# High and low parts of the softmax rows interleaved and turned by one DMA, with GpSimd's second mask half tied to the low part

## The edit

The high and low parts lie side by side in one buffer each for the rows and for the turned blocks, so that one DMA transpose of 512 KB, issued once the low part is there, takes the place of two. L648 goes to the end of its step on VectorE, and the row sums, the residual additions and the statistics move to steps that have a L648 behind them or none. GpSimd waits, ahead of the second mask half of tile n, until L648 of chunk n - 6 has ended. The number of tiles turned by DMA can now differ by chunk, but all four values are 2, as before.

```diff
-        rows = [sb(f"rows_{h}", [P, ROW_RING, BY_DMA, CH], f16) for h in ("high", "low")]
-        pT = [sb(f"pT_{h}", [P, P_RING, TILES, BLOCKS, P], f16) for h in ("high", "low")]
+        rows = sb("rows", [P, ROW_RING, max(BY_DMA), 2, CH], f16)
+        pT = sb("pT", [P, P_RING, TILES, 2, BLOCKS, P], f16)
...
                 sp.wait_ge(row_high_ready, C + 1)
-                sp.dma_start(to[0], of[0], transpose=True).then_inc(dma_turned[C % P_RING], 16)
                 sp.wait_ge(row_low_ready, C + 1)
-                sp.dma_start(to[1], of[1], transpose=True).then_inc(dma_turned[C % P_RING], 16)
+                sp.dma_start(pT[:, C % P_RING, 0:D].rearrange("p t h b q -> p (t h b) q"),
+                             rows[:, C % ROW_RING, 0:D].rearrange("p t h c -> p (t h c)"),
+                             transpose=True).then_inc(dma_turned[C % P_RING], 16)
...
-                if r == 5 and g >= 2:
+                if r == 7 and g >= 2:
                     store(g - 2)
...
-                if r == 0 and g >= 2:
+                if r == 2 and g >= 2:
                     normalize(g - 2)
...
                 make_mask(2 * n)
+                wait(pool, row_low_ready, n - 5)
                 make_mask(2 * n + 1)
...
-                C, late = divmod(t + 7, 4)
-                if late == 0 and 0 <= C < N_TILES:
-                    split_rows_low(C)
                 if scored and pair % 2 == 1:
                     set_bias(pair // 2)
...
-                    if k == 3:
+                    if k == 5:
                         row_sums(U)
...
-                        finish(U // THIRDS, k)
+                if g is not None:
+                    if k == 9:
+                        add_residual(g, (0, 1))
+                    if k == 13:
+                        add_residual(g, (2, 3))
+                    if k in (10, 11, 14, 15):
+                        statistics(g, {10: 0, 11: 1, 14: 2, 15: 3}[k])
+                C, late = divmod(t + 7, 4)
+                if late == 0 and 0 <= C < N_TILES:
+                    split_rows_low(C)
```

More of the change, by code:

```diff
@@ L61, in build @@
     P_RING, ROW_RING, ADJ_RING, X_RING = 3, 3, 5, 3
-    BY_DMA = 2
-    BY_PE = TILES - BY_DMA
+    BY_DMA = (2, 2, 2, 2)
     BLOCKS = CH // P
-    AT_ONCE = BLOCKS // BY_PE
     HALF = COLS // 2
+    parts, part_of = [], []
+    for C in range(N_TILES):
+        at_once = BLOCKS // (TILES - BY_DMA[C % CHUNKS])
+        for b in range(0, BLOCKS, at_once):
+            part_of += [len(parts)] * at_once
+            parts.append((C, b, at_once, BY_DMA[C % CHUNKS]))
+    starts = {BLOCKS * C + b: n for n, (C, b, _, _) in enumerate(parts)}
     K_EDGES = (0, 12, 24, 36, 44, 48)
@@ L156, in build @@
         for t in range(FIRST, LAST):
-            turns += [("p", t // AT_ONCE)] * (0 <= t < TURNS and t % AT_ONCE == 0)
+            turns += [("p", starts[t])] if t in starts else []
             turns += [("o", o_at(t))] * (o_at(t) is not None)
@@ L207, in rows_are_turned @@
         def rows_are_turned(eng, C):
-            eng.wait_ge(dma_turned[C % P_RING], 32 * (C // P_RING + 1))
+            eng.wait_ge(dma_turned[C % P_RING], 16 * (C // P_RING + 1))
         block = ctx.enter_context(nc.Block())
@@ L232, in turn_rows @@
                 wait(sp, pv_done, BLOCKS * (C - P_RING + 1))
-                to = [pT[h][:, C % P_RING, 0:BY_DMA].rearrange("p t b q -> p (t b) q") for h in range(2)]
-                of = [rows[h][:, C % ROW_RING].rearrange("p t c -> p (t c)") for h in range(2)]
+                D = BY_DMA[C % CHUNKS]
                 sp.wait_ge(row_high_ready, C + 1)
-                sp.dma_start(to[0], of[0], transpose=True).then_inc(dma_turned[C % P_RING], 16)
                 sp.wait_ge(row_low_ready, C + 1)
-                sp.dma_start(to[1], of[1], transpose=True).then_inc(dma_turned[C % P_RING], 16)
+                sp.dma_start(pT[:, C % P_RING, 0:D].rearrange("p t h b q -> p (t h b) q"),
+                             rows[:, C % ROW_RING, 0:D].rearrange("p t h c -> p (t h c)"),
+                             transpose=True).then_inc(dma_turned[C % P_RING], 16)
             def store(g):
@@ L371, in turn_k, with turn_p @@
                 last.then_inc(turned, 1)
[L373 to L376, removed]
-                    pe.wait_ge(exp_done, TILES * (U + 1))
[L378 to L382, removed]
+            def turn_p(part):
+                C, first, at_once, D = parts[part]
+                U, j = divmod(C, CHUNKS)
+                b = take_bank("p", part)
+                if j == 0 and first == 0:
+                    pe.wait_ge(exp_done, TILES * (U + 1))
+                for i in range(TILES - D):
+                    for k in range(at_once):
+                        at, of = (i * at_once + k) * P, j * CH + (first + k) * P
+                        last = nc.tensor.transpose(b[:, at:at + P], scores[:, U % 2, D + i, of:of + P], ident[:])
                 last.then_inc(turned, 1)
@@ L413, in product @@
                 C, b = divmod(s, BLOCKS)
-                pe.wait_ge(low_ready, s // AT_ONCE + 1)
+                pe.wait_ge(low_ready, part_of[s] + 1)
                 if b == 0:
@@ L421, in product @@
                 n = U % THIRDS * STEPS + j
-                high, low = (pT[h][:, C % P_RING, :, b] for h in range(2))
+                high, low = (pT[:, C % P_RING, :, h, b] for h in range(2))
                 nc.tensor.matmul(O[:], v[0][:, n], high, start=(j == 0), stop=False)
@@ L437, in _ @@
             for t in range(FIRST, LAST):
-                if 0 <= t < TURNS and t % AT_ONCE == 0:
-                    turn_p(t // AT_ONCE)
+                if t in starts:
+                    turn_p(starts[t])
                 if o_at(t) is not None:
@@ L490, in shrinks, with split_high @@
                 nc.scalar.activation(shrink[:, U % 2], fall[:], ACT.Exp).then_inc(shrunk, 1)
[L492 to L497, removed]
+            def split_high(part):
+                C, b, at_once, D = parts[part]
+                act.wait_ge(turned, turn_of["p", part] + 1)
+                wait(act, pv_done, BLOCKS * (C - P_RING) + b + at_once)
+                nc.scalar.activation(pT[:, C % P_RING, D:TILES, 0, b:b + at_once].rearrange("p t b q -> p t (b q)"),
+                                     bank("p", part)[:, 0:(TILES - D) * at_once * P].rearrange("p (t c) -> p t c", t=TILES - D),
                                      ACT.Copy, scale=PROB_SHIFT).then_inc(high_ready, 1)
@@ L501, in split_rows_high @@
                 U, j = divmod(C, CHUNKS)
-                act.wait_ge(exp_done, TILES * U + BY_DMA)
+                D = BY_DMA[j]
+                act.wait_ge(exp_done, TILES * U + D)
                 if C >= ROW_RING:
                     rows_are_turned(act, C - ROW_RING)
-                nc.scalar.activation(rows[0][:, C % ROW_RING], scores[:, U % 2, 0:BY_DMA, j * CH:(j + 1) * CH],
+                nc.scalar.activation(rows[:, C % ROW_RING, 0:D, 0], scores[:, U % 2, 0:D, j * CH:(j + 1) * CH],
                                      ACT.Copy, scale=PROB_SHIFT).then_inc(row_high_ready, 1)
@@ L523, in _ @@
             for t in range(FIRST, LAST):
-                if 0 <= t < TURNS and t % AT_ONCE == 0:
-                    split_high(t // AT_ONCE)
+                if t in starts:
+                    split_high(starts[t])
                 if t % STEPS == 1 and 1 <= t // STEPS <= UNITS:
@@ L631, in set_fall, with split_low @@
                                                op0=ALU.mult, op1=ALU.subtract).then_inc(fall_ready, 1)
[L633 to L637, removed]
+            def split_low(part):
+                C, b, at_once, D = parts[part]
+                dve.wait_ge(high_ready, part + 1)
+                wait(dve, pv_done, BLOCKS * (C - P_RING) + b + at_once)
+                high, low = (pT[:, C % P_RING, D:TILES, h, b:b + at_once].rearrange("p t b q -> p t (b q)")
                              for h in range(2))
                 nc.vector.scalar_tensor_tensor(
-                    out=low, in0=bank("p", turn)[:, 0:BY_PE * AT_ONCE * P].rearrange("p (t c) -> p t c", t=BY_PE),
+                    out=low, in0=bank("p", part)[:, 0:(TILES - D) * at_once * P].rearrange("p (t c) -> p t c", t=TILES - D),
                     scalar=PROB_SHIFT, in1=high, op0=ALU.mult, op1=ALU.subtract).then_inc(low_ready, 1)
@@ L648, in split_rows_low @@
                 nc.vector.scalar_tensor_tensor(
-                    out=rows[1][:, C % ROW_RING], in0=scores[:, U % 2, 0:BY_DMA, j * CH:(j + 1) * CH], scalar=PROB_SHIFT,
-                    in1=rows[0][:, C % ROW_RING], op0=ALU.mult, op1=ALU.subtract).then_inc(row_low_ready, 1)
+                    out=rows[:, C % ROW_RING, 0:D, 1], in0=scores[:, U % 2, 0:D, j * CH:(j + 1) * CH], scalar=PROB_SHIFT,
+                    in1=rows[:, C % ROW_RING, 0:D, 0], op0=ALU.mult, op1=ALU.subtract).then_inc(row_low_ready, 1)
             def merge(U):
@@ L683, in reciprocal_sums, with add_residual @@
```

(30 more changed lines are left out.)

## The program it belongs to

```python
anchor_adj = jnp.einsum('md,de,ne->mn', xx_anchor, weight, input)
scores = jnp.where(adj > 0, anchor_adj, NEG_PAD)
atten = jax.nn.softmax(scores / TEMPERATURE, axis=1)
x = _layernorm(x + atten @ input, axis=-1)      # xx_anchor is x; adj is int32, 6144 x 6144
```

## Where the time went without the edit

| | |
|---|---|
| median of 3 runs | 1016.41 us (1016.34 to 1016.76) |
| profiled execution, its span | 1016.81 us, 1015.0 us |
| busy | PE 933.1 us (92%), DVE 943.0 (93%), ACT 648.0 (64%), POOL 781.9 (77%) |
| chain that ended last | PE 40%, DVE 30%, issue 20%, ACT 4%, POOL 3% |
| TensorE waiting for VectorE's use of the scores (L405 behind L614) | 34.0 us and 8.2 us |
| GpSimd's mask steps alone, at 509.77 and 510.90 us | L284 1.05 us, L282 1.04 us |
| the 144 L648: start of the first and of the last | 43.9 us, 994.2 us |
| L692 in the chain of waits, at 553.78 and at 561.37 us | 1.05 us, 0.34 us |
| landing of the transposes and of the adjacency loads, median | 5.8, 5.5 and 4.9 us |

### One profiled run, no edit

The page is one execution under the profiler, slowest core; times in us unless marked ns, Lnnn a source line. Parts: engine busy times, 40 slices in busy tenths (PEclk is TensorE's granted clock), DMA queues, the critical chain, the costliest instruction groups (busy, mean ns, idle before and its releaser), DMA issues.

```text
span 1015.0 us, 15863 instructions
## 1 busy us (share of the span) xinstructions
PE 933.1 (92%) x4926; PEld 503.6 (50%) x4926; DVE 943.0 (93%) x1641; ACT 648.0 (64%) x827; POOL 781.9 (77%) x699
## 2 busy tenths in 40 slices
PE   3789998998998998999999999899899899899996
PEld 1345554554554554554554455455455455455453
DVE  6898999999999999999999999999999999999985
ACT  2677666665666765765766666676566676576572
POOL 2998787986986986987887788798698698698610
PEclk9999999999999999999999999999999999999999
DMA  9699999997998999899899899899899999989743
GB/s 282 202 226 252 252 266 217 267 262 198 250 270 223 237 262 255 205 255 274 198 262 258 202 262 251 209 266 271 190 261 254 236 237 263 248 216 272 167 95 70
DMA packets 364740, 237.06 MB, mean 234 GB/s; under 512 B 309232, under 2 KB 327792, under 8 KB 364656
## 3 DMA queue, kind: packets, MB, share of 16 engines
q1 hardware_dynamic: 364656, 236.05, 96.8%
HBM read 157.35 MB, written 3.15 MB: 158 GB/s over the span
## 4 chain that ended last, share of the span: by engine, by line
PE 40%; DVE 30%; issue 20%; ACT 4%; POOL 3%; DMA 1%; DVEq 1%; SPq 0%; POOLq 0%; ACTq 0%
DVE scores L614 13%; DVE rows_low L648 6%; PE O L423 6%; PE O L425 6%; PE O L424 6%; PE S L405 5%; PE S L407 5%; PE S L406 5%; PE T L381 5%; ACT pT_high L496 2%; ACT scores L483 2%; DVE acc L663 2%; DVE x_res L692 2%; DVE nbias L624 1%; POOL mask L284 1%
## 5 line engine op out<-in xcount | busy, mean ns | idle before, releaser
L483 ACT ACTIVATE scores<-scores,nbias,e_row 128x2048 f32<-128x2048 f32 x144 | 301.7, 2095 | 207.0 <-DVE nbias L624 206.8
L282 POOL TENSOR_SCALAR mask<-adj_sb 128x1024 bf16<-128x1024 int32 x288 | 324.2, 1126 | 118.3 <-DVE peak L614 55.7
L284 POOL TENSOR_SCALAR mask<-mask 128x1024 bf16<-128x1024 bf16 x288 | 383.9, 1333 | 23.8
L405 PE MATMUL S<-kT,qT_high 128*128 128x512 f16 x576 | 220.4, 383 | 43.1 <-DVE half_peak L614 34.0
L639 DVE SCALAR_TENSOR_TENSOR pT_low<-T,pT_high 128x512 f16<-128x512 f32 x288 | 197.5, 686 | 47.9 <-ACT pT_high L496 41.5
L648 DVE SCALAR_TENSOR_TENSOR rows_low<-scores,rows_high 128x1024 f16<-128x1024 f32 x144 | 224.1, 1557 | 0.0
L406 PE MATMUL S<-kT,qT_high 128*128 128x512 f16 x576 | 219.5, 381 | 0.0
L407 PE MATMUL S<-kT,qT_low 128*128 128x512 f16 x576 | 219.3, 381 | 0.0
L423 PE MATMUL O<-pT_high,v_high 128*128 128x512 f16 x576 | 218.3, 379 | 0.9 <-DVE pT_low L639 0.6
L424 PE MATMUL O<-pT_low,v_high 128*128 128x512 f16 x576 | 218.3, 379 | 0.0
L425 PE MATMUL O<-pT_high,v_low 128*128 128x512 f16 x576 | 218.3, 379 | 0.0
(11 more groups left out here) (77 smaller groups left out, 630.3 us busy)
## 6 DMA issues: line engine op xcount, KB each, us to landing
adj_sb<-in_adj_dram SPq DMA_DIRECT2D x288, 512.0 KB, 4.9
x_res<-in_x_dram SPq DMA_DIRECT2D x12, 256.0 KB, 3.2
out_dram<-o_sb SPq DMA_DIRECT2D x11, 256.0 KB, 3.0
scores<-in_L_gnn_input_dram SPq DMA_DIRECT2D x3, 768.0 KB, 7.9
pT_high<-rows_high SPq DMA_TRANSPOSE x144, 5.8
pT_low<-rows_low SPq DMA_TRANSPOSE x144, 5.5
scores<-in_L_gnn_input_dram SPq DMA_DIRECT2D x1, 512.0 KB, 8.7
scores<-in_L_gnn_input_dram SPq DMA_DIRECT2D x1, 256.0 KB, 6.4
```

The source lines that it names most:

```text
L282: nc.gpsimd.tensor_scalar(half_mask, adj_sb[:, m % ADJ_RING], 1.0, 0.0, ALU.min, ALU.max).then_inc(clamped, 1)
L284: nc.gpsimd.tensor_scalar(half_mask, half_mask, BIG, -BIG, ALU.mult, ALU.add).then_inc(mask_ready, 1)
L405: nc.tensor.matmul(b, qT[0][:, g % 2, rows], kT[:, 0, cols], start=True, stop=False)
L483: nc.scalar.activation(p, p, ACT.Exp, bias=nbias[:, U % 2, i:i + 1], scale=e_row[:, U // THIRDS % 2, i:i + 1], accum_out=sums[:, U % 3, i: ...
```

## Timing with the edit

Change in run time: -4.9%.

The changed kernel took 966.53 us (966.49 to 966.68, 4 runs) against 1016.38 us beside it: a ratio of 0.9511, 95% interval 0.9494 to 0.9527, 49.9 us less. The range of the prediction held it, 10.5 us above its likeliest value.

A forecast was written before the change was run, and what follows sets the result against it. The prediction took VectorE's time to bound the kernel, down to the point where TensorE alone sets the pace. From 1016.4 us it took 40 for the splits and 20 for additions and row sums: 956 us, range 936 to 986.

The forecast's parts named there:

- The mechanism that the prediction named: On VectorE, the low split L648 stands still during a GpSimd mask step: 2.00 us instead of 1.22, mean 1557 ns.
- 40 forecast: VectorE's 144 low splits running undisturbed: 49 us would go, counted as 40 because GpSimd falls behind when normalizing a group.
- 20 forecast for these two: Residual additions (37.5 us, 783 ns each against 0.34 undisturbed) and row sums, moved ahead of L648 on VectorE: 20 us more.
- All of it lies on VectorE's part of the path, 60 us together: The step taking all VectorE time saved, 60 us together, off the kernel's 1016.4 us.
- The floor: Where TensorE alone sets the pace: 5.94 us between two L648 without masks against 6.65 average, at most 100 us gained.
- The rival, adjacency loads held back by the later and larger transpose: On the DMA queue: GpSimd starves, a tile takes 6.8 us, 1038 us in all; slower was given 0.08.

## Review

### Why the prediction was right, and where its sum went wrong

The main cause: at the end of each group of rows VectorE has the residual additions and sums to do beside its usual work, GpSimd's mask steps stretched those of its instructions that read two tensors from SBUF, the residual additions above all, and TensorE stood idle for want of an empty score bank. The new wait and the new order together keep GpSimd off these instructions. TensorE's waits for VectorE fell from 42.2 to 1.8 us, 40 of the 49.9 us gained. Taking out the wait alone gave 37.8 us back (1004.35 us); keeping it only in the five tiles of twelve around the end of a group gave 972.67 us, so 31.7 of those 37.8 us lie there.

The mechanism that the prediction named was right. It said that the low split of the rows and the residual additions stood still behind a GpSimd mask step, and that holding the second mask half until the split is over would free them. The split's mean fell from 1557 to 1292 ns (38.1 us, 40 forecast), the residual additions from 783 to 341 ns (23.0 us) and the row sums by 3.5 us (20 forecast for these two). The two engines exclude each other both ways: with the wait released one instruction ahead of the split, a mask step that began 0.15 us behind a split took 1.96 us instead of 1.04, the split its usual 1.21. The Trainium skill says the same on its page "SBUF — State Buffer", section "SBUF: two separate sides": VectorE and GpSimd share a pair of ports as an exclusive lock, whoever starts first keeps it for the whole instruction, and a VectorE instruction with two SBUF inputs is in this against a GpSimd instruction that reads SBUF. The traces agree: the mask additions, which read PSUM and one SBUF tensor, lay between 1.21 and 1.29 us in both kernels, whatever GpSimd did, while the split and the residual additions, with two SBUF inputs, did not keep their times.

The step that failed is "All of it lies on VectorE's part of the path, 60 us together": it took every microsecond that VectorE would save off the kernel's time. VectorE gave up 68 us and the kernel 49.9. In the larger part of a group TensorE had been busy 52.42 of 53 us already, so a stretched split cost less than its own length there: with the wait dropped in the seven tiles of twelve away from the end of a group, the splits took 9.8 us more and the kernel 6.1. With the wait alone in the old kernel, VectorE gave up 38 us and the kernel only 20.8. With the wait released ahead of the split, the split was nearly as short as after the change (1325 ns), yet the residual additions stretched to 696 ns and the kernel took 1009.61 us.

The floor was wrong too. It was read as 5.94 us per tile from two splits at the end of the kernel; the mean with TensorE full is 6.26 us, as the run with half of the low split left out shows. At the end of the kernel a tile holds fewer TensorE instructions: 125 in 25 us are about 30 in 5.94 us, while 536 in 100 us are about 34 in 6.26 us. From 6.65 that leaves 143 x 0.39, about 56 us, not 100, and the likeliest value, 956 us, lay below what even that run took, 960.37 us. That the forecast came within 10.5 us is in part luck: the 60 us, summed up without the end of a group, happened to lie beside the 56 us that TensorE leaves.

The rival, adjacency loads held back by the later and larger transpose, did not come: GpSimd's waits for adjacency data were 11.4 us before and 9.3 after. With two transposes put back the kernel took 967.99 us, 1.5 us more and within the measurement, so no effect of the merged DMA is shown. A mere slowing of GpSimd does not explain it either: the changed kernel makes the same masks and moves the same bytes in less time, 246 GB/s on average where it was 234.

What stays open: how the 27.5 us of the new order divide between its moves, which were not tried one by one. GpSimd's normalization, put two tiles later, is one of them: its wait for the statistics fell from 36.4 to 0.4 us, and what that is worth is not known. Of the 9.5 us outside TensorE's shown waits, about 8 are laid to the same waits by an estimate alone.

### What to carry to other kernels

Before a stretched instruction is priced by its mean times its count, ask in which stretch the engine that sets the pace waits for it: windows of a third of a period found the 3.4 to 3.7 us lost at the end of a group, which the average over 100 us showed as 95% for both engines. Where GpSimd has slack, one wait that releases it behind VectorE's instructions with two SBUF inputs keeps the two apart; here it gave 20.8 us alone and 49.9 us together with an order that puts those instructions into the gap. Where the wait releases GpSimd decides: one instruction too early left 7.1 of the 49.9 us. A floor is read over a whole period with the limiting engine full, not between two neighbouring marks.

### What the hardware showed beside this

An addition of 128x128 that takes 0.34 us alone took 1.09 us behind a mask step, 3.2 times as long; the split of 128x1024 went from 1.22 to 2.00 us, 1.6 times as long. So the short instruction lost more in proportion. One transpose of 512 KB landed in 6.9 us (median), where the two of 256 KB, put back into the changed kernel, took 5.9 and 5.5 us, with no measurable difference to the kernel's time.
